# Attention beside a mixture of experts on one core: splitting of weights moved to other places in the step, and half of the causal masks moved from TensorE to VectorE

## What was changed

In step 6 of a round, a piece of the query, key and value weights that has no slot left (one of the four) is split after the kept output at the end of the step: on ScalarE before the first exponential of the next step, on VectorE between the maxima of heads 0 and 1. The output weights are split in two steps: pieces 0 and 1 at the end of step 1, pieces 2 and 3 in step 2 (on VectorE after the rotation of the queries, before the maximum of head 2). For heads 2 and 3 the mask matmul goes, and VectorE adds the mask to the diagonal 128x128 block in PSUM before it takes the maximum.

```diff
         def weight_slots(plan):
             first = [k for k, names in enumerate(plan) if "kv" in names][0]
-            return [min(first + d, len(plan) - 1) for d in range(DC)]
+            return [first + d for d in range(DC)]
...
@@ TensorE: scores
                         last = nc.tensor.matmul(dst[:, a:b], q[:, h, :], k[:, a:b],
-                                                start=(n == 0), stop=(n == 2 and not diagonal))
-                    if diagonal:
+                                                start=(n == 0), stop=(n == 2 and not (diagonal and h < 2)))
+                    if diagonal and h < 2:
                         last = nc.tensor.matmul(dst[:, b - P:b], ident_r[:, :], mask_r[:, :], start=False, stop=True)
...
@@ ScalarE: step
                 if i == 2 and cur:
-                    for h in range(GROUP):
-                        split_wo(it, h)
+                    split_wo(it, 2)
+                    split_wo(it, 3)
...
                 if val:
                     keep_o(pit, pi)
+                if i == 1 and cur:
+                    split_wo(it, 0)
+                    split_wo(it, 1)
+                late = [d for d in range(DC) if split[d] is not None and split[d] >= len(plan) and nx_round(it)]
+                for d in late[:1]:
+                    split_qkv(it + 1, d)
                 if nx:
                     exp(nit, ni, 0)
+                for d in late[1:]:
+                    split_qkv(it + 1, d)
...
@@ VectorE: maximum, step
             def maximum(it, i, h):
                 dve.wait_ge(scored, 4 * count(it, i) + h + 1)
+                if h >= 2:
+                    block = p_s[h % 2][:, i * P:(i + 1) * P]
+                    nc.vector.tensor_tensor(block, block, mask[:, :], ALU.add).then_inc(masked, 1)
+                    dve.wait_ge(masked, 2 * count(it, i) + h - 1)
...
-                if i == 2 and cur:
-                    for h in range(GROUP):
-                        split_wo(it, h)
...
                     if "s2" in names:
+                        if i == 2:
+                            split_wo(it, 2)
+                            split_wo(it, 3)
                         maximum(it, i, 2)
...
                 if val:
                     keep_o(pit, pi)
+                if i == 1 and cur:
+                    split_wo(it, 0)
+                late = [d for d in range(DC) if split[d] is not None and split[d] >= len(plan) and nx_round(it)]
                 if nx:
                     maximum(nit, ni, 0)
+                for d in late[:1]:
+                    split_qkv(it + 1, d)
+                if i == 1 and cur:
+                    split_wo(it, 1)
+                if nx:
                     maximum(nit, ni, 1)
+                for d in late[1:]:
+                    split_qkv(it + 1, d)
```

More of the change, by code:

```diff
@@ L1042, in stage_attention @@
         qk_turned, qk_hi, qk_lo = sem("a_qk_turned"), sem("a_qk_hi"), sem("a_qk_lo")
-        scored, maxed, exped = sem("a_scored"), sem("a_maxed"), sem("a_exped")
+        scored, masked, maxed, exped = sem("a_scored"), sem("a_masked"), sem("a_maxed"), sem("a_exped")
         inverted, normed = sem("a_inverted"), sem("a_normed")
```

## What the kernel has to compute

```python
B, S, D = 4, 1024, 512            # 16 query heads, 4 key/value heads, head size 128
xn = layernorm(x)
q, k, v = xn @ Wq, xn @ Wk, xn @ Wv          # fp32
q, k = rope(q) * xscale, rope(k) / xscale
scores = where(causal, q @ k.T / sqrt(128), -inf)
s = (softmax(scores) @ v) @ Wo
g = silu(mixture_of_experts(xn))             # 8 experts, top 2, width 1792
out = x + s * g
```

## Baseline

| what | value |
| --- | --- |
| time, median of 3 | 4383.4 us (4382.16 to 4383.41) |
| profiled execution: its time, its span | 4377.99 us, 4376.2 us |
| TensorE (PE) busy | 4138.8 us, 95% of the span |
| VectorE (DVE) busy | 2434.2 us, 56% |
| ScalarE (ACT) busy | 1879.8 us, 43% |
| GpSimd (POOL) busy | 938.2 us, 21% |
| mean granted clock of TensorE | 0.984 |
| mask matmul, L1311 | 512 of them, median 223 ns, from 2114.5 us on |
| one VectorE operation 128x128 from PSUM (L1559, a_ktl) | 0.28 us |
| one low part of the output weights, L1578 | 0.68 to 0.99 us |

### Profiler output for the unedited kernel

The page is one execution under the profiler, slowest core; times in us unless marked ns, Lnnn a source line. Parts: engine busy times, 40 slices in busy tenths (PEclk is TensorE's granted clock), DMA queues, the critical chain, the costliest instruction groups (busy, mean ns, idle before and its releaser), DMA issues.

```text
span 4376.2 us, 65137 instructions
## 1 busy us (share of the span) xinstructions
PE 4138.8 (95%) x21938; PEld 3553.4 (81%) x21938; DVE 2434.2 (56%) x4360; ACT 1879.8 (43%) x3872; POOL 938.2 (21%) x1315
## 2 busy tenths in 40 slices
PE   4699999999999999999899998999989999899997
PEld 4588888888889999999788887888878888787885
DVE  7534444343435445544566666666666666766566
ACT  2333333333334444444444455444554444544444
POOL 5200000000000000000333343323333333323333
PEclk9799999999999999999999999999999999999999
DMA  7553333333334444444200022000130001200001
GB/s 261 197 177 115 110 116 114 115 111 105 109 114 158 146 146 146 158 146 146 76 25 10 24 70 86 25 10 24 59 97 11 24 18 62 83 27 25 16 24 63
DMA packets 302630, 388.24 MB, mean 89 GB/s; under 512 B 14096, under 2 KB 205584, under 8 KB 302480
## 3 DMA queue, kind: packets, MB, share of 16 engines
q1 hardware_dynamic: 282080, 331.02, 23.4%
q0 software_dynamic: 11520, 37.76, 2.9%
q10 hardware_dynamic: 8880, 17.56, 1.0%
HBM read 327.76 MB, written 58.53 MB: 88 GB/s over the span
## 4 chain that ended last, share of the span: by engine, by line
PE 41%; DVE 4%; issue 4%; ACT 2%; DMA 1%; POOL 0%; DVEq 0%; ACTq 0%; POOLq 0%; SPq 0%
PE a_ps L1308 9%; PE a_po L1334 8%; PE a_pm L1258 7%; PE a_pm L1351 6%; PE a_ppt L1322 5%; PE a_pm L1273 3%; PE a_ps L1273 1%; PE a_ppt L1284 1%; PE a_ps L1311 1%; DMA a_yg<-expert_out,a_idx 1%; DVE a_nmax L1537 1%; ACT a_wh L1454 1%; DVE a_wl L1573 0%; DVE a_ptl L1549 0%; DVE a_yg L1594 0%
## 5 line engine op out<-in xcount | busy, mean ns | idle before, releaser
L788 PE MATMUL e_up<-e_xth,e_up_hi 128*128 128x512 f32 (+1 forms) x2128 | 764.9, 359 | 4.7 <-DVE e_xtl L879 4.7
L788 PE MATMUL e_up<-e_xtl,e_up_hi 128*128 128x512 f32 (+1 forms) x2128 | 763.6, 359 | 0.0
L788 PE MATMUL e_up<-e_xth,e_up_lo 128*128 128x512 f32 (+1 forms) x2128 | 763.6, 359 | 0.0
L887 DVE TENSOR_TENSOR e_h<-e_up,e_gate 128x512 f32<-128x512 f32 (+1 forms) x266 | 163.8, 616 | 1057.4 <-ACT e_gate L838 1057.4
L838 ACT ACTIVATE e_gate<-e_up 128x512 f32<-128x512 f32 (+1 forms) x266 | 143.1, 538 | 1124.1 <-PE e_up L788 1124.1
L1186 POOL TENSOR_SCALAR a_prob<-a_prob,a_recip 128x896 f32<-128x896 f32 (+7 forms) x512 | 395.8, 785 | 971.4 <-DVE a_recip L1542 970.5
L1549 DVE TENSOR_TENSOR a_ptl<-a_ppt,a_pth 128x512 fp32r<-128x512 f32 x576 | 385.7, 686 | 329.1 <-ACT a_pth L1441 329.1
L1441 ACT ACTIVATE a_pth<-a_ppt 128x512 fp32r<-128x512 f32 x576 | 331.2, 596 | 526.7 <-PE a_ppt L1322 526.7
L1431 ACT ACTIVATE a_prob<-a_ps,a_nmax 128x896 f32<-128x896 f32 (+7 forms) x512 | 379.2, 742 | 293.5 <-DVE a_nmax L1537 293.0
L788 PEld LDWEIGHTS e_up<-e_xth,e_up_hi 128*128 128x128 f32 x2128 | 399.9, 188 | 54.9 <-issue 5.1
L788 PEld LDWEIGHTS e_up<-e_xth,e_up_lo 128*128 128x128 f32 x2128 | 400.0, 188 | 48.9
(11 more groups left out here) (252 smaller groups left out, 8488.2 us busy)
## 6 DMA issues: line engine op xcount, KB each, us to landing
e_raw<-in_L_ffn_w SPq DMA_DIRECT2D x405, 512.0 KB, 3.8
a_raw<-in_L_attn_Wq SPq DMA_DIRECT2D x16, 1024.0 KB, 5.1
a_raw<-in_L_attn_Wo SPq DMA_DIRECT2D x16, 1024.0 KB, 5.7
expert_out<-e_yo ACTq DMA_DIRECT2D x10, 1024.0 KB, 6.1
r_xin<-in_L_attn_x SPq DMA_DIRECT2D x8, 1024.0 KB, 7.6
xn_rows<-r_xn SPq DMA_DIRECT2D x8, 1024.0 KB, 5.3
xt_hi<-r_xth SPq DMA_DIRECT2D x8, 1024.0 KB, 12.8
xt_lo<-r_xtl SPq DMA_DIRECT2D x8, 1024.0 KB, 13.2
```

The costliest lines, as they stand in the source:

```text
L788: last = nc.tensor.matmul(p_up[m % 2][k][:, 0:n], ws[:, m % ROOM, k, d, :], xs[:, d, 0:blocks * P].rearrange("p (b t) -> p b t", t=P)[:, : ...
```

## Timing with the edit

Change in run time: -1.1%.

The changed kernel takes 4338.59 us (median of 4, 4337.84 to 4339.56) where the kernel before takes 4383.4 us (median of 4, 4382.16 to 4386.41): a ratio of 0.9894, 95% interval 0.9881 to 0.9906. The profiled executions have spans of 4376.2 and 4337.8 us, 38.4 us apart; the kernel before was timed again beside the experiments at 4380.3 to 4380.8 us. So the gain is 38 to 45 us, about 1%, clear of the noise, and the traces explain the 38.4.

The account below looks back on a forecast made before the run. TensorE bounds attention, with waits on VectorE in a few places of each round. Masks 30, next round's weights 13 and output weights 13, minus 19 given back, make 37 us less: 4346 us, range 4325 to 4373.

Parts of the forecast that it names:

- Splitting of the next round's weights: Step 6: one of three low parts moves behind the turned keys, 0.9 us in each of 15 rounds, 13 us less.
- Splitting of the output weights: Four low parts ahead of the queries' rotation, a 27.0 us wait: nearly gone, part back at the turned keys, 13 us net.
- Masks: Heads 2 and 3: 256 mask matmuls at 0.12 us, 30 us off; VectorE's additions give back 19 in about 32 steps.
- The slack that the forecast saw in most steps: VectorE has slack for 0.7 us of additions in most steps, but not in four rounds where a batch's output is gated.
- The strongest case for the other side: Head 3's exponential precedes ScalarE's turned copies; short slack everywhere costs 45 to 90 us, up to 4415 us; slower 0.04.

## Review

### Why the forecast of 4346 us held, and where two of its terms did not

The main cause of the 38 to 45 us is the moved splitting of weights: alone, it made the kernel 20.7 us faster (4359.59 against 4380.33 us), and outside two stalls for instructions it made attention 25.5 us shorter of the change's 27.4. The second cause is that these two stalls of TensorE, 13.3 us, are gone from the changed kernel; they went with the mask matmuls, for they are gone too where the masks alone are moved. The masks, as work taken from TensorE, gave 2 us.

(A plain round is one in which no batch's output is gated. A step is counted from the turning of its queries on TensorE: step 3 then holds the wait behind the splitting of the output weights, step 7 the one behind the splitting of the next round's weights.)

- **Splitting of the next round's weights, forecast 13 us: held.** One low part of 0.9 us was taken from ahead of the turned keys. With the splits alone, the wait there went from 1.75 to 0.89 us, 0.86 us in each of 15 rounds, 13 us.
- **Splitting of the output weights, forecast 13 us net of a wait of 27: held, with two misses in it that cancel.** The wait for the rotation of the queries fell from 27.3 to 6.6 us, and steps 2 and 3 of all rounds together got 12.6 us shorter with the splits alone, the stalls left aside: 17.4 us less in the plain rounds and 4.8 more in those behind the end of a batch, where gating stands in the same steps. The forecast had about half of the wait come back at the turned keys; with the splits alone 0.38 us a round came back there (5 us), and the 4.8 us in the rounds with gating were not in the forecast. In the changed kernel the wait in step 3, new in each plain round, is 0.93 us, of which 0.35 is left without the mask additions.
- **Masks, forecast 30 us off and 19 back, 11 net: mis-sized, 2 net.** A mask matmul did cost 0.12 us: the steps in which nothing waits for VectorE (0, 4, 5 and 6 of a plain round) got 0.21 to 0.25 us shorter for two of them. But only 15 of the 30 us came even without the additions: the changed kernel without them against the one with the splits alone, outside the stalls. Where TensorE waits for VectorE anyway, it reaches the wait sooner and waits longer: step 3 got 0.13 us longer, step 7 only 0.12 us shorter, the 27 steps in which a batch's output is gated 1 us in all, and step 1 only 0.07, since TensorE's weight load waits 0.43 us for the sum of the rotated queries where it waited 0.20. The additions then gave back 13 us, in the traces as in the times with all mask matmuls kept (4359.59 without additions, 4372.34 with them), and not where the forecast put the loss: 12 us in steps 3 and 7 of the plain rounds (0.57 and 0.33 us a round), and 1 us in the 27 gated steps, where the forecast had 19. (The sum of those 27 steps differs by up to 2 us between kernels that are alike in them.) The slack that the forecast saw in most steps was there in six of eight; in steps 3 and 7 it was missing, in every plain round.
- **Not in the forecast: 13.3 us of stalls for instructions.** The kernel before stands still for 4.27 and 4.60 us at the two back edges of its last loop of rounds, and the step around them is 6.0 and 7.3 us longer than its neighbours (the granted clock is 0.65 behind the first). The waits, without a releaser, stood in the trace of the kernel before, but no term was made of them. They are reloads of the loop's code: the queue that loads TensorE's instructions moves 82 packets with them, 64 without, 73 where one of the two was there. TensorE's old program had them with the other engines' programs old (8.9 us of waits at the two back edges), with the splits moved (14.1 us), and with additions as well (12.8 us); every kernel with fewer mask matmuls in the earlier loops had none of these two. With the splits alone the kernel still has both, and their steps are 9.5 and 9.9 us longer than their neighbours, which is nearly all of the 21 us between it and the changed kernel (4359.59 and 4338.59 us, timed on two chips).

So the total came out near, 37 us forecast against 38.4 in the traces, because the missing 9 us of the masks' term and the stalls that nobody counted nearly cancel. That is luck: of the 40.7 us that attention got shorter, 27.4 have causes that the forecast spoke of.

The strongest case for the other side was that head 3's later exponential, ahead of ScalarE's copies of the turned queries and keys, would hold up every step, 45 to 90 us (by its own numbers a time of 4417 us, where it said 4415). That chain is the one by which the additions cost time: maximum of head 3, its exponential on ScalarE, the copies of the turned queries and keys (in step 7 with the weights' high and low parts before them). But in plain rounds it is the last to end only in steps 3 and 7. It was dearest with the masks alone moved and the splits left where they were: 4372.77 us against 4380.33, and 6.2 us more than before outside the stalls. There the wait in step 7 rose to 2.21 us, and in half of the plain rounds the clock fell behind it, which made the step 1.8 us longer instead of 0.23. The parts of the change are thus not a sum: the moved splits keep this wait at 1.34 us, and no plain round shows a fallen clock there.

The Trainium skill ("VectorE: DVE Perf Modes", the section on the TRN2 errata) prices a VectorE operation from PSUM to SBUF at 120 cycles plus one for each element at 0.96 GHz, an estimate of 0.26 us for 128 elements. The mask addition reads PSUM and writes PSUM; the trace has a median of 0.29 us for it, and 0.32 us from its start to that of the maximum that waits for it.

On the stalls the Trainium skill ("Runtime: NRT & Kernel Launch", the section on instruction fetch mechanics) says that code comes in blocks of 16 KiB, and that a taken branch to code outside the current window of two pages makes the engine wait for its fetch. The trace agrees on the packets' size (1.34 MB in 82) and on the wait at a back edge. It differs on the window's size: in plain rounds of the first loop, whose body has 756 matmuls and as many weight loads (740 of each in the changed kernel), no instruction packet moves at all (none between 2280 and 2560 us in either kernel), and by the section's 256 instructions to a block these alone are an estimate of six blocks, so TensorE holds more than two. That is not at odds with the 128 KiB that the same section gives for TensorE's instruction memory.

What stays open is the rule by which TensorE's earlier code decides whether the last loop is loaded again, why the stalls were longer with the splits moved, and what makes the difference between the 38 us of the traces and the 45 us of the timed runs; the kernel before alone was timed at medians from 4380.3 to 4383.4 us.

### What to carry to other kernels

Work moved off the bottleneck engine is worth its price there only in the steps in which that engine waits for nobody; count those steps, and in the others follow the chain of the helping engine to the next thing the bottleneck engine needs. Moving a piece out from between two dependent operations of the helper (0.86 us for each piece of 0.9) was worth more here than 256 matmuls less. And a wait of the bottleneck engine with no releaser at a loop's back edge is a term of its own: count the instruction packets before and after, since a few dozen fewer matmuls in earlier loops removed it here.

### What the runs showed of the hardware that was not expected

- A loop body was loaded again at its back edges in some programs (9 packets, 4.3 to 7.1 us of standing still) and not in another with the same body and as many matmuls ahead of it in attention: there 38 mask matmuls stood ahead of attention's first projection instead of in its earlier steps and loops.
- With the masks alone moved, the same wait of 2.21 us at the same place was followed by full clock in one round (23 matmuls begun in 4 us) and by a mean of 0.61 in another (11 matmuls).
- In the changed kernel the low part of an output weight took 0.68 us on VectorE at the end of the program's step 1 and about 1.0 us in its step 2 (two in 2.00 us); what slowed it wasn't tested.
